# Attention scores as three one-pass products of rounded parts in 32-row tiles, in a pre-norm attention and ternary feed-forward block

## The chip, the cores and the metric

One core of one Trainium2 chip. The metric is the device time of the whole program in microseconds; the kernel before was run three times, and the median is compared.

## The reference

The input x is 4 sequences of 2048 rows of 512. Cut to what matters:

```
x = x + attn(layernorm(x))
x = x + ffn(layernorm(x))

def attn(x):                      # 16 heads of 32, window of 128 keys to each side
    q, k, v = x @ wq.T + bq, x @ wk.T + bk, x @ wv.T + bv
    scores = einsum('bhqd,bhkd->bhqk', q, k) * 32 ** -0.5 + window_bias
    return einsum('bhqk,bhkd->bhqd', softmax(scores), v) @ wo.T + bo

def ffn(x):
    w_scale = mean(abs(weight))
    q_weight = sign(weight) * (abs(weight) > 0.5 * w_scale)
    i_scale = max(abs(x)) / 127   # over all of x
    q_input = clip(round(x / i_scale), -128, 127)
    return q_input @ q_weight.T * w_scale * i_scale + bias
```

Since i_scale is a maximum over all rows, the feed-forward part can begin only when attention has ended.

## The kernel before

The 8192 rows are 64 blocks of 128, and four blocks are a chunk (CB = 4, 16 chunks). A chunk has 16 slots: slot s works on block q = s // 4 and head group g = s % 4, that is, four heads of 32 columns. Each engine's program is written out by hand in one `step` per chunk (half, phase); `steps` runs chunks 0, 1, a hardware loop of three rounds over chunks 2 to 13, and chunks 14 and 15. A sequence is four chunks (phase 0 to 3).

Per slot, in this order, PE does: `attend` (probabilities times v, of two slots ago, L994), `score` (L964, this slot), `turn` for heads 0 and 1 of the slot before (transposes of probabilities, L977), in slots 2 to 5 the transposes of one x block of the next chunk (L919), the first half of the slot's unit (L894 to L896), `turn` for heads 2 and 3 and of the spread sums (L977, L981), and the second half of the unit. A unit is a projection of 128 columns or rows by 512: the table PLAN gives slot 0 Q2, 1 Q3, 2 O, 3 to 5 V0 to V2, 6 O, 7 to 9 K0 to K2, 10 O, 11 K3, 12 V3, 13 Q0, 14 O, 15 Q1. K, Q and V units are for the next chunk. All units use one bank, pj, so a unit waits for unit_free of the one before; the engine that takes the result out of pj does so in the next slot. So K and Q results are taken out in slots 0, 1, 2, 8, 9, 10, 12 and 14, V results in 4, 5, 6, 13, O results in 3, 7, 11, 15.

Projections run as three products of float32r parts (`product`): high times high, low times high, high times low. Scores are one native float32 product per head and piece of the window:

```
last = nc.tensor.matmul(scores[h][:, at:at + hi - lo], queries_t[part, g, rows_q],
                        keys_t[part, g, lo:hi], start=(j == 0), stop=(j == len(pieces) - 1),
                        tile_position=(part.start, 0), skip_group_check=True)
```

The head's 32 rows of the contraction are a row tile of the array, and each head has a bank of its own. The window is 384 keys in a ring of eight blocks (keys_t). Where it wraps round the ring's end (block 3 of phase 1, block 0 of phase 2) it is two pieces; at the first and last block of a sequence it is 256 keys.

VectorE per slot: takes out O (`finish_out`, L676) or V (`finish`, L644), `normalise` (L751, after attend), `invert` (L734), `maximum` for heads 0 and 1 (L744, scores plus mask and minimum of the negative, after the scores), copy of turned head 1 (L730), `maximum` for heads 2 and 3, in slots 2 to 5 the low part of x (L632), copy of turned head 3, after an O unit the statistics of x1 (L685 to L689), in slots 8 to 11 statistics of x (L616, L619), in 12 to 15 the norm (L623). ACT per slot: takes out K or Q with its bias (`keep`, L518), the copies of turned heads 0 and 2 (L544), four exponentials (L551).

The last stage (from about 1606 us) reads x1 back from the output tensor in pairs of blocks (`load_y`), scales (ACT, L595), rounds (L845), transposes, copies the integers (ACT, L601), multiplies by the ternary weights (L1066), adds x1 (L851) and stores. Y_IN = 24 blocks are held, 16 of them in x1_early, loaded during the last chunk, and 8 in the ring of keys.

Of the kernel before, what the change touches and what calls it, by code (L numbers as in the profile page):

```python
# [17 lines left out]
F32 = mybir.dt.float32  # L18
F32R = mybir.dt.float32r
# [5 lines left out]
P = 128  # L25
# [10 lines left out]
CB = 4  # L36
# [5 lines left out]
SEQ_CHUNKS = SEQ // CHUNK  # L42
Y_IN = 24
Y_EARLY = 16
Y_OUT = 8
# [41 lines left out]
def preln_block_kernel(nc, x, wq, bq, wk, bk, wv, bv, wo, bo, wf, bf, out):  # L87
# [5 lines left out]
    with ctx:  # L93
# [16 lines left out]

        keys_t = sb("keys_t", [P, GROUPS, RING * P], F32)
        queries_t = sb("queries_t", [P, GROUPS, CHUNK], F32)

# [78 lines left out]
        unit_done = sem("unit_done")  # L192
        unit_high = sem("unit_high")
        x_turned = sem("x_turned")
        x_high = sem("x_high")
# [36 lines left out]
        def units(c, first, last):  # L232

            base = UNIT0 + c * len(FULL) + (1 if first else 0)
            return [(s, kind, i, base + j) for j, (s, kind, i) in enumerate(step_units(first, last))]

        def unit_in(c, first, last, s):
# [23 lines left out]
        def seen(phase, s):  # L261
# [3 lines left out]
            if s < 0:  # L265
# [12 lines left out]

        late = keys_t[:, :, :].rearrange("p g n -> p (g n)").rearrange("p (b n) -> p b n", n=D)
        y_in_pair = [x1_early[:, i:i + 2, :] for i in range(0, Y_EARLY, 2)]  # L280
        y_in_pair += [late[:, i:i + 2, :] for i in range(0, Y_IN - Y_EARLY, 2)]
        y_in = [y_in_pair[i // 2][:, i % 2, :] for i in range(Y_IN)]
# [7 lines left out]
                    for i in range(2) for j in range(2)]  # L290
        int_cols = [queries_t[:, i, :].bitcast(BF16)[:, 0:D] for i in range(GROUPS)]
        y_bank_t = [banks[i][:, 0:D // 2].bitcast(BF16) for i in range(Y_BANKS)]
# [20 lines left out]
        def _(sp):  # L313
# [31 lines left out]
            def step(c, half, first, last, phase):  # L345
                us = units(c, first, last)
                for s, kind, i, u in us:
# [7 lines left out]
                    if kind == "O":  # L355
# [151 lines left out]
        def _(act):  # L507
# [5 lines left out]
            def keep(kind, i, u, half, bank=pj):  # L513

                act.wait_ge(unit_done, u + 1)
                to, bias = ((queries_t[:, i, :], bias_q) if kind == "Q" else
                            (keys_t[:, i, half * CHUNK:(half + 1) * CHUNK], bias_k))
                nc.scalar.activation(to, bank[:, :], ACT.Identity, bias=bias[:, i:i + 1]).then_inc(unit_free, 1)  # L518

# [6 lines left out]
            for name in HEAD:  # L526
                if name[0] == "w":

                    for t in range(KT):
                        act.wait_ge(w_turned, r + 1)  # L530
                        nc.scalar.copy(w_hi[name[1]][:, t, :], scores[r % 4][:, :]).then_inc(w_high, 1)
                        r += 1
                    continue
                if name[0] == "X":
                    head_x(int(name[1:]), u, head_bank[u % 4])
                u += 1
            act.wait_ge(consts, N_CONST)
            act.wait_ge(b_loaded, 5 * 16)

# [48 lines left out]

            act.wait_ge(y_scaled, 2)

            def affine(b):
# [20 lines left out]
        def _(dve):  # L612
# [21 lines left out]

            def finish(kind, i, u, half, pj=pj):

                if kind in "QK":
                    dve.wait_ge(unit_done, u + 1)
                    to, bias = ((queries_t[:, i, :], bias_q) if kind == "Q" else
                                (keys_t[:, i, half * CHUNK:(half + 1) * CHUNK], bias_k))  # L640
                    nc.vector.tensor_scalar(to, pj[:, :], bias[:, i:i + 1], None, ALU.add).then_inc(unit_free, 1)
                elif kind == "V":
# [47 lines left out]

            r = u = hi = 0
            for name in HEAD:
# [19 lines left out]
                else:  # L712
                    finish(name[0], int(name[1:]), u, 0, head_bank[u % 4])
                u += 1
# [39 lines left out]
            def step(c, half, first, last, phase):  # L754
                for s in range(SLOTS):
# [119 lines left out]
        def _(pe):  # L875
# [79 lines left out]
            def score(n, c, q, g, half, phase, keys):  # L955
# [3 lines left out]
                rows_q = slice(q * P, (q + 1) * P)  # L959
                for h in range(HG):  # L960
                    pe.wait_ge(max_done, count((n - 1) * HG + h + 1))
                    part = slice(h * DH, (h + 1) * DH)
                    for j, (lo, hi, at) in enumerate(pieces):
                        last = nc.tensor.matmul(scores[h][:, at:at + hi - lo], queries_t[part, g, rows_q],  # L964
                                                keys_t[part, g, lo:hi], start=(j == 0), stop=(j == len(pieces) - 1),
                                                tile_position=(part.start, 0), skip_group_check=True)
                    last.then_inc(qk_done, 1)

# [137 lines left out]
```

## Time and profile before

| | us |
|---|---|
| median of 3 runs | 1705.06 (1703.74 to 1706.88) |
| the profiled execution | 1705.82 |
| its span | 1704.0 |
| PE busy | 1652.5 (97%) |
| PE weight loads busy | 1213.2 (71%) |
| DVE busy | 1257.1 (74%) |
| ACT busy | 1086.8 (64%) |
| POOL busy | 280.1 (16%) |

The span is what the profiler covers of the execution; the program's own time is 1.8 us longer. Busy shares are an average over the prologue (to about 50 us), 256 slots (to about 1588 us) and the last stage. PE is TensorE, DVE is VectorE, ACT ScalarE, POOL GpSimd. The granted TensorE clock was 0.992 of full speed over the span.

### The profile page before, as it was taken

How to read it: one execution, taken by the hardware profiler on the slowest of the kernel's cores; microseconds unless marked ns; L12 is line 12 of the kernel's file. 1: busy time of each engine (PE TensorE's matmuls, PEld its weight loads, DVE VectorE, ACT ScalarE, POOL GpSimd, SP SyncE). 2: the span in 40 equal slices, each digit the busy share in tenths (PEclk: the TensorE clock that was granted, in tenths of full speed). 3: DMA queues.
4: the chain of work that ended last, by engine and by line, in shares of the span. 5: the costliest groups of instructions: out<-in, count | busy, mean ns of one | idle time of the engine just before them, and what ended most of it. 6: DMA issues, size and time to landing. Idle time of an engine off the chain costs nothing.

```text
span 1704.0 us, 47154 instructions
## 1 busy us (share of the span) xinstructions
PE 1652.5 (97%) x15366; PEld 1213.2 (71%) x15377; DVE 1257.1 (74%) x3907; ACT 1086.8 (64%) x2955; POOL 280.1 (16%) x467
## 2 busy tenths in 40 slices
PE   7999999999999999999999999999999999997698
PEld 6677777777777777777777777777777777764454
DVE  5677777777777777777777777777777777677577
ACT  2566666666666666666666666666666666664497
POOL 1111111111211111111211111111211111111100
PEclk9999999999999999999999999999999999998799
DMA  5000101010100101010110101010010101012396
GB/s 173 26 27 26 51 14 51 27 45 20 51 26 26 45 22 51 26 39 26 40 38 27 39 28 51 26 39 26 27 51 26 40 27 51 21 44 75 109 378 249
DMA packets 48666, 93.09 MB, mean 55 GB/s; under 512 B 4512, under 2 KB 4512, under 8 KB 48416
## 3 DMA queue, kind: packets, MB, share of 16 engines
q1 hardware_dynamic: 48416, 89.93, 15.4%
q8 instruction: 135, 2.21, 0.5%
q14 instruction: 115, 0.94, 0.2%
HBM read 56.37 MB, written 33.55 MB: 53 GB/s over the span
## 4 chain that ended last, share of the span: by engine, by line
PE 95%; issue 2%; DVE 1%; DMA 1%; ACT 1%; POOL 0%; DVEq 0%; POOLq 0%; SPq 0%; ACTq 0%
PE bank L977 21%; PE bank L894 14%; PE bank L896 14%; PE bank L895 14%; PE bank L964 12%; PE bank L994 11%; PE bank L1066 3%; PE bank L981 2%; PE bank L919 2%; PE bank L1063 1%; PE bank L1056 1%; DMA probs<-in_L_attn_wk_dram 0%; PE bank L887 0%; ACT probs L551 0%; DMA probs<-in_L_attn_wq_dram 0%
## 5 line engine op out<-in xcount | busy, mean ns | idle before, releaser
L551 ACT ACTIVATE probs<-probs,neg_max 128x384 f32<-128x384 f32 (+1 forms) x1024 | 609.9, 599 | 15.9 <-DVE neg_max L744 15.8
L744 DVE CUSTOM_DVE_ANT_0 probs<-bank,mask 128x384 f32<-128x384 f32 (+1 forms) x1024 | 510.8, 536 | 119.2 <-PE bank L964 116.8
L544 ACT COPY probs_t<-bank 128x384 f32<-128x384 f32 (+1 forms) x512 | 238.3, 465 | 451.5 <-PE bank L977 445.8
L977 PEld LDWEIGHTS bank<-ident,probs 128*128 128x128 f32 x2944 | 332.4, 141 | 166.4 <-issue 126.8
L977 PE MATMUL bank<-ident,probs 128*128 128x128 f32 x2944 | 422.9, 278 | 6.4 <-DVE probs_t L730 3.1
L730 DVE COPY probs_t<-bank 128x384 f32<-128x384 f32 (+2 forms) x512 | 312.0, 609 | 79.5 <-PE bank L981 79.1
L470 POOL COPY spread<-inv_sum 128x128 f32<-128x128 f32 x256 | 74.5, 291 | 1165.6 <-DVE inv_sum L734 1121.5
L964 PE MATMUL bank<-keys_t,queries_t 32*128 32x384 f32 (+2 forms) x2304 | 233.0, 483 | 0.8 <-DVE v L644 0.8
L994 PE MATMUL bank<-probs_t,v 128*32 128x128 f32 x5888 | 215.1, 278 | 13.1 <-issue 7.4
L994 PEld LDWEIGHTS bank<-probs_t,v 128*32 128x32 f32 x5888 | 146.4, 110 | 104.5 <-issue 95.8
L551 ACT ACTIVATION_READ_ACCUMULATOR probs<-probs,neg_max 128x1 f32 x1024 | 195.1, 190 | 0.0
L751 DVE TENSOR_TENSOR att<-bank,probs_t 128x128 f32<-128x128 f32 x256 | 74.3, 290 | 114.2 <-PE bank L994 105.4
L964 PEld LDWEIGHTS bank<-keys_t,queries_t 32*128 32x128 f32 x2304 | 91.5, 184 | 52.3 <-issue 51.1
L894 PE MATMUL bank<-wo_hi,att_hi 128*128 128x512 f32 x256 | 112.7, 440 | 2.5 <-POOL att_lo L462 2.5
L894 PE MATMUL bank<-xt_hi,wq_hi 128*128 128x512 f32 x256 | 111.3, 435 | 0.1
L894 PE MATMUL bank<-xt_hi,wk_hi 128*128 128x512 f32 x256 | 111.1, 434 | 0.1
L894 PE MATMUL bank<-wv_hi,xt_hi 128*128 128x512 f32 x256 | 111.1, 434 | 0.0
L896 PE MATMUL bank<-wo_hi,att_lo 128*128 128x512 f32 x256 | 102.0, 399 | 0.0
L896 PE MATMUL bank<-xt_hi,wq_lo 128*128 128x512 f32 x256 | 101.1, 395 | 0.0
L896 PE MATMUL bank<-xt_hi,wk_lo 128*128 128x512 f32 x256 | 101.0, 395 | 0.0
L896 PE MATMUL bank<-wv_hi,xt_lo 128*128 128x512 f32 x256 | 100.9, 394 | 0.0
L895 PE MATMUL bank<-wo_lo,att_hi 128*128 128x512 f32 x256 | 100.8, 394 | 0.0
(114 smaller groups left out, 2278.8 us busy)
## 6 DMA issues: line engine op xcount, KB each, us to landing
x_in<-in_L_attn_x_dram SPq DMA_DIRECT2D x16, 1024.0 KB, 5.5
x_res<-in_L_attn_x_dram SPq DMA_DIRECT2D x64, 256.0 KB, 2.7
out_dram<-x_res SPq DMA_DIRECT2D x64, 256.0 KB, 2.0
out_dram<-v SPq DMA_DIRECT2D x32, 512.0 KB, 5.9
x_early<-out_dram SPq DMA_DIRECT2D x24, 512.0 KB, 5.1
keys_t<-out_dram SPq DMA_DIRECT2D x8, 512.0 KB, 6.0
probs<-in_L_attn_wk_dram SPq DMA_DIRECT2D x1, 1024.0 KB, 8.1
probs_t<-in_L_attn_wv_dram SPq DMA_DIRECT2D x1, 1024.0 KB, 10.6
```

The costliest lines, as they stand in the source:

```text
L470: nc.gpsimd.tensor_copy(spread[:, parity, :, :], inv_sum[:, parity, :].unsqueeze(2).to_broadcast([P, HG, DH])).then_inc(spread_done, 1)
L544: nc.scalar.copy(probs_t[:, parity, h * WIN + keys[0] * P:h * WIN + keys[1] * P], t_bank[0][:, keys[0] * P:keys[1] * P]).then_inc(out_even, 1)
L551: nc.scalar.activation(probs[:, j, cols], probs[:, j, cols], ACT.Exp, bias=neg_max[:, j:j + 1], scale=-1.0, accum_out=row_sum[:, j:j + 1]) ...
L730: nc.vector.tensor_copy(probs_t[:, parity, h * WIN + lo:h * WIN + hi], t_bank[1][:, lo:hi]).then_inc(out_odd, 1)
L744: nc.vector.tensor_tensor_reduce(out=probs[:, j, cols], in0=scores[h][:, cols], in1=mask[:, cols], scale=-SCALE, scalar=FAR, op0=ALU.add, ...
L751: nc.vector.tensor_tensor(att[:, block_parity, g, :], o_bank[:, g * P:(g + 1) * P], probs_t[:, parity, HG * WIN:PT_W], ALU.mult).then_inc( ...
L894: nc.tensor.matmul(dst, stat_hi(t), mov_hi(t), start=(t == 0), stop=False)
L895: nc.tensor.matmul(dst, stat_hi(t), mov_lo(t), start=False, stop=False)
L896: last = nc.tensor.matmul(dst, stat_lo(t), mov_hi(t), start=False, stop=(t == KT - 1))
L964: last = nc.tensor.matmul(scores[h][:, at:at + hi - lo], queries_t[part, g, rows_q], keys_t[part, g, lo:hi], start=(j == 0), stop=(j == le ...
L977: last = nc.tensor.transpose(t_bank[h % 2][:, j * P:(j + 1) * P], probs[:, parity * HG + h, j * P:(j + 1) * P], ident[:, :])
L994: last = nc.tensor.matmul(o_bank[h * DH:(h + 1) * DH, g * P:(g + 1) * P], v[:, k, col:col + DH], probs_t[:, parity, h * WIN + j * P:h * WI ...
```

## The change

Keys and queries are kept as a high part (float32r, rounded by ACT) and a low part (float32r, what VectorE computes as pj plus bias minus high part). The score of a head is then high times high, low query times high key, high query times low key, in one bank, the first product of all four heads before the second of all four. The bank pj is released by VectorE for K and Q units too; ACT's copy counts on a new semaphore, kq_high. In the last stage 16 blocks are held in place of 24: 6 in x1_early, 4 in x_in and 6 in probs, which is free only after the last transposes; the integers that were in queries_t lie in x_res, so ACT also waits for the x1 stores.

```diff
-Y_IN = 24
-Y_EARLY = 16
+Y_IN = 16
+Y_EARLY = 6
...
-        keys_t = sb("keys_t", [P, GROUPS, RING * P], F32)
-        queries_t = sb("queries_t", [P, GROUPS, CHUNK], F32)
+        keys_hi = sb("keys_hi", [P, GROUPS, RING * P], F32R)
+        keys_lo = sb("keys_lo", [P, GROUPS, RING * P], F32R)
+        queries_hi = sb("queries_hi", [P, GROUPS, CHUNK], F32R)
+        queries_lo = sb("queries_lo", [P, GROUPS, CHUNK], F32R)
...
-        late = keys_t[:, :, :].rearrange("p g n -> p (g n)").rearrange("p (b n) -> p b n", n=D)
+        late = probs[:, :, :].rearrange("p a b -> p (a b)").rearrange("p (b n) -> p b n", n=D)
...
-                            for p in range(q * Y_EARLY // 2 // CB, (q + 1) * Y_EARLY // 2 // CB):
+                            for p in ([q] if q < CB - 1 else range(CB - 1, (Y_EARLY + CB) // 2)):
                                 load_y(p)
...
-            sp.wait_ge(qk_done, BLOCKS * HEADS)
-            for p in range(Y_EARLY // 2, Y_IN // 2):
+            sp.wait_ge(turned, BLOCKS * HEADS)
+            for p in range((Y_EARLY + CB) // 2, Y_IN // 2):
                 load_y(p)
...
             def keep(kind, i, u, half, bank=pj):
 
                 act.wait_ge(unit_done, u + 1)
...
-                nc.scalar.activation(to, bank[:, :], ACT.Identity, bias=bias[:, i:i + 1]).then_inc(unit_free, 1)
+                nc.scalar.activation(to, bank[:, :], ACT.Identity, bias=bias[:, i:i + 1]).then_inc(kq_high, 1)
...
             act.wait_ge(y_scaled, 2)
+            for i in range(2):
+                act.wait_ge(x1_stored[i], 16 * BLOCKS // 2)
...
-            def finish(kind, i, u, half, pj=pj):
+            def finish(kind, i, u, half, kq=None, pj=pj):
 
                 if kind in "QK":
+                    dve.wait_ge(kq_high, kq + 1)
...
+                    nc.vector.scalar_tensor_tensor(out=lo_t, in0=pj[:, :], scalar=bias[:, i:i + 1], in1=hi_t.bitcast(F32),
+                                                   op0=ALU.add, op1=ALU.subtract).then_inc(unit_free, 1)
...
                     if has_previous:
                         invert(n - 1, 1 - parity)
+                    if done and done[0] in "KQ":
+                        finish(*done, 1 - half, kq_before(c, s - 1))
                     maximum(n, parity, 0, keys)
...
+                for k, (queries, keys_part) in enumerate(((queries_hi, keys_hi), (queries_lo, keys_hi), (queries_hi, keys_lo))):
+                    for h in range(HG):
+                        if k == 0:
+                            pe.wait_ge(max_done, count((n - 1) * HG + h + 1))
+                        part = slice(h * DH, (h + 1) * DH)
+                        for j, (lo, hi, at) in enumerate(pieces):
+                            last = nc.tensor.matmul(scores[h][:, at:at + hi - lo], queries[part, g, rows_q],
+                                                    keys_part[part, g, lo:hi], start=(k == 0 and j == 0),
+                                                    stop=(k == 2 and j == len(pieces) - 1),
+                                                    tile_position=(part.start, 0), skip_group_check=True)
+                        if k == 2:
+                            last.then_inc(qk_done, 1)
```

On PE, a slot with the window in one piece, from attend to the start of a Q unit. Before:

```order
L994 MATMUL bank<-probs_t,v 32x128 x11
L964 MATMUL bank<-keys_t,queries_t 128x384 [waits max_done] x4
L977 MATMUL bank<-ident,probs 128x128 [waits out_even,exp_done]
L977 MATMUL bank<-ident,probs 128x128 x2
L977 MATMUL bank<-ident,probs 128x128 [waits out_odd,exp_done]
L977 MATMUL bank<-ident,probs 128x128 x2
L894 MATMUL bank<-xt_hi,wq_hi 128x512 [waits unit_free]
```

The same place in the changed kernel:

```order
L1020 MATMUL bank<-probs_t,v 32x128 x11
L988 MATMUL bank<-keys_hi,queries_hi 128x384 [waits max_done] x4
L988 MATMUL bank<-keys_hi,queries_lo 128x384 x4
L988 MATMUL bank<-keys_lo,queries_hi 128x384 x4
L1003 MATMUL bank<-ident,probs 128x128 [waits out_even,exp_done]
L1003 MATMUL bank<-ident,probs 128x128 x2
L1003 MATMUL bank<-ident,probs 128x128 [waits out_odd,exp_done]
L1003 MATMUL bank<-ident,probs 128x128 x2
L916 MATMUL bank<-xt_hi,wq_hi 128x512 [waits unit_free]
```

Four native products have become twelve; the rest, and its waits, stand as they did.

On DVE, the beginning of a slot that takes out a K unit. Before, it goes from `invert` (L734) straight to the first `maximum`:

```order
L751 TENSOR_TENSOR att<-bank,probs_t 128x128 [waits out_odd,pv_done]
L734 RECIPROCAL inv_sum<-row_sum 128x4 [waits exp_done]
L744 ISA probs,neg_max<-bank,mask 128x384 [waits qk_done,turned]
L744 ISA neg_max 128x1
L744 ISA probs,neg_max<-bank,mask 128x384 [waits qk_done,turned]
```

In the changed kernel:

```order
L771 TENSOR_TENSOR att<-bank,probs_t 128x128 [waits out_odd,pv_done]
L754 RECIPROCAL inv_sum<-row_sum 128x4 [waits exp_done]
L659 SCALAR_TENSOR_TENSOR keys_lo<-bank,bias_k,keys_hi 128x512 [waits kq_high]
L764 ISA probs,neg_max<-bank,mask 128x384 [waits qk_done,turned]
L764 ISA neg_max 128x1
L764 ISA probs,neg_max<-bank,mask 128x384 [waits qk_done,turned]
```

The low part stands between them; it counts unit_free, on which the PE row with that wait hangs.

## Rows read from the trace of the kernel before

**Rows 1.** The page's chain that ended last, shares by engine.
```profile
PE 95%; issue 2%; DVE 1%; DMA 1%; ACT 1%; POOL 0%; DVEq 0%; POOLq 0%; SPq 0%; ACTq 0%
```
**Rows 2.** Timeline of PE, slot 8 of chunk 5: start us, duration us, instruction, count.
```profile
575.24 0.86 PE L994 MATMUL bank<-probs_t,v 128*32 128x128 f32 x24
576.03 0.93 PE L964 MATMUL bank<-keys_t,queries_t 32*128 32x384 f32 x8
576.89 0.87 PE L977 MATMUL bank<-ident,probs 128*128 128x128 f32 x6
577.52 0.47 PE L894 MATMUL bank<-xt_hi,wk_hi 128*128 128x512 f32 x1
...
581.24 0.86 PE L994 MATMUL bank<-probs_t,v 128*32 128x128 f32 x24
```
**Rows 3.** Timeline of ACT and DVE in the same slot.
```profile
575.35 0.69 ACT L518 ACTIVATE keys_t<-bank,bias_k 128x512 f32<-128x512 f32 x1
...
576.26 0.29 DVE L751 TENSOR_TENSOR att<-bank,probs_t 128x128 f32<-128x128 f32 x1 [0.34 <-PE bank L994]
576.47 0.17 DVE L734 RECIPROCAL inv_sum<-row_sum 128x4 f32<-128x4 f32 x1
577.16 0.56 DVE L744 CUSTOM_DVE_ANT_0 probs<-bank,mask 128x384 f32<-128x384 f32 x1 [0.52 <-PE bank L964]
```
**Rows 4.** Timeline of PE and DVE, slot 1 of chunk 4, at a sequence's edge.
```profile
437.79 0.72 PE L964 MATMUL bank<-keys_t,queries_t 32*128 32x256 f32 x8
438.44 0.66 PE L977 MATMUL bank<-ident,probs 128*128 128x128 f32 x4
438.86 0.47 PE L894 MATMUL bank<-xt_hi,wq_hi 128*128 128x512 f32 x1
...
438.23 0.17 DVE L734 RECIPROCAL inv_sum<-row_sum 128x4 f32<-128x4 f32 x1
```
**Rows 5.** Timeline of PE, two float32r products of a projection unit in turn.
```profile
616.30 0.39 PE L896 MATMUL bank<-wo_hi,att_lo 128*128 128x512 f32 x1
616.53 0.40 PE L894 MATMUL bank<-wo_hi,att_hi 128*128 128x512 f32 x1
```
**Rows 6.** Timeline, first slot of chunk 10: window in two pieces, at a loop end.
```profile
1012.09 0.96 PE L964 MATMUL bank<-keys_t,queries_t 32*128 32x128 f32 x16
1012.98 0.88 PE L977 MATMUL bank<-ident,probs 128*128 128x128 f32 x6
...
1014.09 0.17 DVE L734 RECIPROCAL inv_sum<-row_sum 128x4 f32<-128x4 f32 x1
```
**Rows 7.** Groups by form (busy us, mean ns); then DVE and PE in the timeline.
```profile
L851 DVE SCALAR_TENSOR_TENSOR v<-bank,small,x_early 128x512 f32<-128x512 f32 x48 | 36.1, 752 | 17.8 <-PE bank L1066 17.8
...
1590.06 0.69 DVE L730 COPY probs_t<-bank 128x512 f32<-128x512 f32 x1 [0.70 <-PE bank L981]
1590.82 0.41 PEld L994 LDWEIGHTS bank<-probs_t,v 128*32 128x32 f32 x16 [1.04 <-issue]
```
**Rows 8.** Timeline of DVE and PE, slot 12 of chunk 5 (start 599.24).
```profile
600.97 0.17 DVE L734 RECIPROCAL inv_sum<-row_sum 128x4 f32<-128x4 f32 x1
601.18 0.56 DVE L744 CUSTOM_DVE_ANT_0 probs<-bank,mask 128x384 f32<-128x384 f32 x1
...
601.55 0.47 PE L894 MATMUL bank<-wv_hi,xt_hi 128*128 128x512 f32 x1
```
**Rows 9.** Timeline of DVE and PE, slot 0 of chunk 4, a new sequence.
```profile
433.38 0.17 DVE L734 RECIPROCAL inv_sum<-row_sum 128x4 f32<-128x4 f32 x1
...
433.71 0.47 PE L894 MATMUL bank<-xt_hi,wq_hi 128*128 128x512 f32 x1
```
**Rows 10.** Last stage: ACT's first affine; its integer copies by form; DMA issues.
```profile
1606.54 0.81 ACT L595 ACTIVATE probs_t<-x_early,y_offset,q_scale 128x512 f32<-128x512 f32 x1 [14.04 <-DVE y_offset L837]
...
L601 ACT COPY queries_t<-bank 128x512 bf16<-128x512 bf16 x64 | 37.4, 584 | 8.9 <-PE bank L1056 3.8
...
x_early<-out_dram SPq DMA_DIRECT2D x24, 512.0 KB, 5.1
```

More of the change, by code:

```diff
@@ L193, in preln_block_kernel @@
         unit_high = sem("unit_high")
+        kq_high = sem("kq_high")
         x_turned = sem("x_turned")
@@ L235, in units, with kq_before @@
             return [(s, kind, i, base + j) for j, (s, kind, i) in enumerate(step_units(first, last))]
+        KQ0 = sum(u[0] in "KQ" for u in HEAD_START)
+        KQ_FULL = sum(k in "KQ" for _, k, _ in FULL)
+        def kq_before(c, s):
+            return KQ0 + c * KQ_FULL + (sum(k in "KQ" and t < s for t, k, _ in FULL) if s >= 0 else -1)
         def unit_in(c, first, last, s):
@@ L277, in preln_block_kernel @@
         wf_stage = x_in
-        late = keys_t[:, :, :].rearrange("p g n -> p (g n)").rearrange("p (b n) -> p b n", n=D)
-        y_in_pair = [x1_early[:, i:i + 2, :] for i in range(0, Y_EARLY, 2)]
-        y_in_pair += [late[:, i:i + 2, :] for i in range(0, Y_IN - Y_EARLY, 2)]
+        late = probs[:, :, :].rearrange("p a b -> p (a b)").rearrange("p (b n) -> p b n", n=D)
+        y_in_pair = [home[:, i:i + 2, :] for home, n in ((x1_early, Y_EARLY), (x_in, CB), (late, Y_IN - Y_EARLY - CB))
+                     for i in range(0, n, 2)]
         y_in = [y_in_pair[i // 2][:, i % 2, :] for i in range(Y_IN)]
@@ L290, in preln_block_kernel @@
                     for i in range(2) for j in range(2)]
-        int_cols = [queries_t[:, i, :].bitcast(BF16)[:, 0:D] for i in range(GROUPS)]
+        int_cols = [x_res[:, i, :].bitcast(BF16)[:, j * D:(j + 1) * D] for i in range(2) for j in range(2)]
         y_bank_t = [banks[i][:, 0:D // 2].bitcast(BF16) for i in range(Y_BANKS)]
@@ L515, in keep @@
                 act.wait_ge(unit_done, u + 1)
-                to, bias = ((queries_t[:, i, :], bias_q) if kind == "Q" else
-                            (keys_t[:, i, half * CHUNK:(half + 1) * CHUNK], bias_k))
-                nc.scalar.activation(to, bank[:, :], ACT.Identity, bias=bias[:, i:i + 1]).then_inc(unit_free, 1)
+                to, bias = ((queries_hi[:, i, :], bias_q) if kind == "Q" else
+                            (keys_hi[:, i, half * CHUNK:(half + 1) * CHUNK], bias_k))
+                nc.scalar.activation(to, bank[:, :], ACT.Identity, bias=bias[:, i:i + 1]).then_inc(kq_high, 1)
             def x_split(c, i):
@@ L535, in _ @@
                     head_x(int(name[1:]), u, head_bank[u % 4])
+                elif name[0] in "KQ":
+                    if name == "K0":
+                        act.wait_ge(b_loaded, 5 * 16)
+                    keep(name[0], int(name[1:]), u, 0, head_bank[u % 4])
                 u += 1
             act.wait_ge(consts, N_CONST)
-            act.wait_ge(b_loaded, 5 * 16)
             def copy_even(n, parity, h, keys):
@@ L633, in x_rest @@
                                         xt_hi[:, :, i * P:(i + 1) * P].bitcast(F32), ALU.subtract).then_inc(done, 1)
-            def finish(kind, i, u, half, pj=pj):
+            def finish(kind, i, u, half, kq=None, pj=pj):
                 if kind in "QK":
[L638 to L641, printed above, removed]
+                    dve.wait_ge(kq_high, kq + 1)
+                    if kind == "Q":
+                        hi_t, lo_t, bias = queries_hi[:, i, :], queries_lo[:, i, :], bias_q
+                    else:
+                        cols = slice(half * CHUNK, (half + 1) * CHUNK)
+                        hi_t, lo_t, bias = keys_hi[:, i, cols], keys_lo[:, i, cols], bias_k
+                    nc.vector.scalar_tensor_tensor(out=lo_t, in0=pj[:, :], scalar=bias[:, i:i + 1], in1=hi_t.bitcast(F32),
+                                                   op0=ALU.add, op1=ALU.subtract).then_inc(unit_free, 1)
                 elif kind == "V":
@@ L689, in x1_stats @@
                 nc.vector.bn_aggr(stat[:, 0:2], bn_x1[:, parity, :]).then_inc(x1_done, 1)
-            r = u = hi = 0
+            r = u = hi = kq = 0
             for name in HEAD:
@@ L712, in _ @@
                 else:
-                    finish(name[0], int(name[1:]), u, 0, head_bank[u % 4])
+                    finish(name[0], int(name[1:]), u, 0, kq, head_bank[u % 4])
+                    kq += name[0] in "KQ"
                 u += 1
@@ L959, in score @@
                 rows_q = slice(q * P, (q + 1) * P)
[L960 to L967, printed above, removed]
+                for k, (queries, keys_part) in enumerate(((queries_hi, keys_hi), (queries_lo, keys_hi), (queries_hi, keys_lo))):
[10 more added lines that the diff above has]
+                            last.then_inc(qk_done, 1)
             def turn(n, parity, h, keys):
```

## The prediction

> **What bounds the kernel now.** I read the chain of waits first: 95% of the span lies on PE [rows 1]. So I laid one slot out by the timeline. The kernel is a row of 256 slots, one for each block of 128 queries and group of four heads. In a plain slot [rows 2] PE starts the attend products at 575.24, the score products at 576.03 (0.79 later), the first transposes at 576.89 (0.86), the first half of the slot's projection unit at 577.52 (0.63), and the next slot at 581.24: 6.00 us. Nearly every inner slot has these steps to 0.01 us. Slots 2 to 5 of a chunk are 0.43 longer, since the x transposes lie between the first transposes and the unit. PE never waits there, so score time saved is saved outright, until something else comes last.
>
> What could come last is the release of bank pj, which the next unit overwrites. The other engines in that slot [rows 3]: ACT copies the finished K unit out of pj, 575.35 to 576.04, and that alone releases it now, 1.5 us ahead of need. VectorE runs normalise at 576.26, the reciprocal at 576.47, and its first maximum at 577.16, when the scores are there. It cannot start normalise sooner: it waits for this slot's attend products.
>
> **The score stage.** A native stage takes 0.86 with 384 keys [rows 2] and 0.65 with 256 at an edge of a sequence, 437.79 to 438.44 [rows 4]. So 128 keys cost 0.21 in four passes, 384 cost 0.64, and 0.22 is fixed (filling, draining, first weight load). Four tiles in turn would make that 0.64 four times, and the eight records of the stage end within 0.93 [rows 2], so the row tiles run side by side. A rounded product of 512 columns on the full array follows its neighbour by 0.23 [rows 5]; by that row 384 columns take 0.17, by a quarter of the native stream 0.16. Three products are 0.48 to 0.52: the new stage is 0.22 + 0.51 = 0.73. **Saving 0.13** in a one-piece slot (bounds 0.10 and 0.16) and two thirds of it, 0.09, with 256 keys.
>
> In 32 slots the window wraps round the ring and comes in pieces of 256 and 128 columns, 0.89 now, 1012.09 to 1012.98 [rows 6]. There are then 24 products and 24 weight loads. No row has a rounded product of 128 columns. From below it takes one pass, but no less than a 128-column weight load, about the 0.11 by which native transposes follow each other (0.63 for six [rows 2]); from above, the four passes of the native one, 0.21. I take 0.11, since the rounded rows of 512 columns are plainly one pass: 3 x (0.12 + 0.11) + 0.22 = 0.91, so no saving. The other end makes 1.20 and is a rival.
>
> A rule of the Trainium skill stands against this term. In "TensorE: Matmul & The Clock Gate", section "Measured speedup vs the span model", four row tiles of 512 columns give 3.07 times the speed and not four. With it a round is 4 x 0.17 / 3.07 = 0.22, the stage about 0.89, and the saving gone. This case's native stage, whose 128 further keys cost 0.21 for all four heads, speaks for four times.
>
> **The new subtraction on VectorE.** Every K and Q unit (8 of 16 in a chunk) is now copied by ACT as the high part, and VectorE then takes pj plus bias minus high part as the low part; only that frees pj. It stands behind the reciprocal and ahead of the first maximum. The nearest row, a scalar_tensor_tensor of 128x512 from a bank, takes 752 ns [rows 7]. An operation follows the reciprocal by 0.21, 600.97 to 601.18 [rows 8]. From the end of a VectorE copy, 1590.06 + 0.69, to the weight load that it releases, 1590.82, pass 0.07 [rows 7], and a product's record follows its load by about 0.02. So the low part makes the unit start 0.21 + 0.75 + 0.09 = **1.05 after the reciprocal**.
>
> - *Plain K and Q slots* (1, 8, 9, 10, 14): 576.47 + 1.05 = 577.52. The unit started at 577.52 [rows 2]. The saving of the score stage becomes a wait for pj, and the slot stays at 6.00: **nothing gained, nothing lost**.
> - *Slot 12* (K3). Slot 11 leaves VectorE behind: with the statistics of x1 and of x on it, it comes to the reciprocal of slot 12 only at 600.97 [rows 8], 1.73 after the slot's start against 1.23 in a plain one [rows 3]. The low part would free pj for 602.02, and the unit started at 601.55: +0.47, in chunks 0 to 13. In the three of them that end a sequence the score stage is 0.21 shorter and PE stands ready sooner: +0.68. 11 x 0.47 + 3 x 0.68 = **+7.2**.
> - *Edge slots*. Products and transposes are shorter there, VectorE's new operation isn't: 438.23 + 1.05 = 439.28 against 438.86, +0.42 [rows 4]; six such places (slot 14 before and slot 1 after a sequence boundary), **+2.5**. At slot 0 of a new sequence VectorE comes late from slot 15: 433.38 + 1.05 = 434.43 against 433.71, +0.72 [rows 9]; three, **+2.2**.
> - *Slot 0 elsewhere*: VectorE is less than 0.1 late from slot 15, by the lag of slot 12 less its statistics of x; ten, +0.7.
> - *Loop ends*. At the two back edges VectorE resumes later than PE: 1014.09 + 1.05 = 1015.14 against 1012.98 + 0.63 = 1013.61 [rows 6]. PE's 1.5 are partly a wait that it had anyway behind the unit. I take 1 each, **+2**, between 0 and 1.5.
> - *First chunk*, slots 1 and 2, short slots like the edge ones: +1, an estimate from those.
>
> Behind the low part the first maximum starts about 0.2 later than now, and with it ACT's exponentials. Their consumers are the transposes of the next slot, over 2 us later, and the copy between them waits for PE as before, so that is hidden. If that slack were gone, it would cost those 0.2 in each of some 100 slots.
>
> **Where the saving counts.** Slots 3 to 7, 11, 13 and 15 (behind V and O units) and slot 2 (x transposes give cover) keep it: 28 one-piece slots per sequence of four chunks, 112, of which I count 108, as some in the last chunk are not bound by PE: 108 x 0.13 = **-14.0**. With 12 at the edges, 12 x 0.09: **-1.1**. Two-piece slots: 0.
>
> **Prologue and last stage.** In the head four banks rotate, so one more operation behind a unit is covered. In the last stage ACT sets the pace: affine 0.81 plus the copy of integers 0.58 make 1.39 us of a block [rows 10]. Sixteen blocks held are 22 us ahead of need, and a pair lands in 5.1 [rows 10]. The six late blocks are now loaded after the last transposes, first used ten blocks into the stage. The new wait of ACT for the x1 stores lies within its wait of 14.04 for y_offset [rows 10]: the last store goes out before the statistics on which y_offset rests are made. Both cost 0. If this cover were gone, each would cost one landing, 5 us at most.
>
> **Sum**: -14.0 - 1.1 + 7.2 + 2.5 + 2.2 + 0.7 + 2 + 1 = +0.5. The profiled execution took 1705.82 (span 1704.0), 0.8 above the median shown; against it 1706.3, against the median 1705.6. I give **1706**. Bounds of this case: saving 0.16 makes -3.5 more; a low part of 0.69 like a two-operand subtraction -4; saving 0.10 makes +3.5; the allowances +-2. That is 1699 to 1712.
>
> **Rivals.**
> 1. *Rounded pieces of 128 columns run four passes* (slower). 1.20 against 0.89, +0.31 in 16 two-piece slots behind V, O or x, in 8 plain K and Q ones where PE is then later than pj, and about 0.25 in 2 more: +8, **1714**. For it: nothing in the trace but the native 0.21; against it: the one-pass pace of 512. It decides from about 0.13 per piece on. Chance 0.28.
> 2. *The low part is covered* (faster): VectorE gets to it early enough or takes much less than 0.75. Then one-piece slots save 0.13 everywhere (190) and the 30 edge ones 0.09, and all pluses fall away: -27, **1678**. Against it: normalise ahead of it waits for attend, which fixes its start. It needs 0.15 less on a chain read to 0.03. Chance 0.10.
> 3. *Row tiles overlap less in one-pass products*, or these run more than one pass. At a stage of 0.90 the relieved slots lose 0.04 instead of gaining 0.13, the plain ones lose 0.03: +21, **1727**; without overlap (12 x 0.17 + 0.22 = 2.26) it is over +300. This is also the case in which the change doesn't do what it says. It decides from a round of 0.21. The speedup of the skill's page "TensorE: Matmul & The Clock Gate" named above would lead here. Chance 0.07.
>
> **How the numbers follow.** Forecast 0.55, rivals 0.28, 0.10, 0.07. Under and over 0.2%, 3.4 us, is what a measurement of this kernel can tell from no change. Of the forecast's 0.55, 0.35 lie within that, 0.10 below and 0.10 above. Faster 0.10 + 0.10 = 0.20; same 0.35; slower 0.10 + 0.28 + 0.07 = 0.45. The range must take in rival 1 and may leave out 2 and 3 (0.17): 1698 to 1718.
>
> **What would show it.** Right: score stages of about 0.73; slots 6, 7, 11 of 5.87; slots 8, 9, 10, 14 still 6.00 with PE's first unit product released by VectorE's keys_lo or queries_lo; slot 12 near 6.5; slots with two pieces at 0.9; the last stage at 1.39 per block. Wrong: 1.2 in two-piece stages (rival 1), K and Q slots of 5.87 (rival 2), a stage of 0.9 in one piece (rival 3), or a wait of PE on ACT's exponentials, which nothing here allows for.

## The result, and the profile after

| | before | after |
|---|---|---|
| median, us | 1704.5 (1703.74 to 1706.88, 4 runs) | 1690.54 (1688.26 to 1691.75, 4 runs) |
| the profiled execution | 1705.82 | 1690.3 |
| its span | 1704.0 | 1688.5 |

The ratio is 0.9913 with a 95% interval of 0.9901 to 0.9925: the change makes the kernel faster by 0.9%. The forecast was 1706 with a range of 1698 to 1718; the time lies 7.5 us below the range. The profiled execution lost 15.5 us of span where the sum had +0.5.

The page's shares of the chain that ended last, kernel after (compare [rows 1]):

```profile
PE 91%; DVE 4%; issue 3%; DMA 1%; ACT 1%; POOL 0%; DVEq 0%; POOLq 0%; SPq 0%; ACTq 0%
```

Four per cent now lie on VectorE. Timeline of all engines, slot 8 of chunk 5, kernel after (start us, duration us; compare [rows 2, 3]):

```profile
571.25 0.86 PE L1020 MATMUL bank<-probs_t,v 128*32 128x128 f32 x24
571.36 0.69 ACT L528 ACTIVATE keys_hi<-bank,bias_k 128x512 fp32r<-128x512 f32 x1
...
572.04 0.45 PE L988 MATMUL bank<-keys_hi,queries_hi 32*128 32x384 f32 x4
...
572.27 0.29 DVE L771 TENSOR_TENSOR att<-bank,probs_t 128x128 f32<-128x128 f32 x1 [0.34 <-PE bank L1020]
572.32 0.34 PE L988 MATMUL bank<-keys_hi,queries_lo 32*128 32x384 f32 x4
...
572.48 0.17 DVE L754 RECIPROCAL inv_sum<-row_sum 128x4 f32<-128x4 f32 x1
572.50 0.34 PE L988 MATMUL bank<-keys_lo,queries_hi 32*128 32x384 f32 x4
572.57 0.72 DVE L659 SCALAR_TENSOR_TENSOR keys_lo<-bank,bias_k,keys_hi 128x512 fp32r<-128x512 f32 x1
...
572.77 0.87 PE L1003 MATMUL bank<-ident,probs 128*128 128x128 f32 x6
...
573.21 0.55 DVE L764 CUSTOM_DVE_ANT_0 probs<-bank,mask 128x384 f32<-128x384 f32 x1
...
573.38 0.19 PEld L916 LDWEIGHTS bank<-xt_hi,wk_hi 128*128 128x128 f32 x1
573.40 0.48 PE L916 MATMUL bank<-xt_hi,wk_hi 128*128 128x512 f32 x1
```

The score stage takes 0.73 (572.04 to 572.77), as forecast. The decisive part is VectorE's. The low part starts 0.09 after the reciprocal, not 0.21; it takes 0.72, not 0.75; and it is over at 573.29, 0.09 before the weight load that needs pj. That load bears no wait. Where it is truly late, the load follows the end by 0.05 (below), so some 0.04 of cover are left. The slot is 5.87 instead of 6.00, although the forecast had it at 6.00.

Slot 12 of chunk 5, and slot 1 of chunk 4 at an edge (compare [rows 4, 8]):

```profile
596.46 0.17 DVE L754 RECIPROCAL inv_sum<-row_sum 128x4 f32<-128x4 f32 x1
...
596.54 0.72 DVE L659 SCALAR_TENSOR_TENSOR keys_lo<-bank,bias_k,keys_hi 128x512 fp32r<-128x512 f32 x1
...
597.31 0.19 PEld L916 LDWEIGHTS bank<-wv_hi,xt_hi 128*128 128x128 f32 x1 [0.32 <-DVE keys_lo L659]
597.31 0.50 PE L916 MATMUL bank<-wv_hi,xt_hi 128*128 128x512 f32 x1
```
```profile
436.33 0.17 DVE L754 RECIPROCAL inv_sum<-row_sum 128x4 f32<-128x4 f32 x1
436.41 0.72 DVE L659 SCALAR_TENSOR_TENSOR queries_lo<-bank,bias_q,queries_hi 128x512 fp32r<-128x512 f32 x1
...
437.19 0.19 PEld L916 LDWEIGHTS bank<-xt_hi,wq_hi 128*128 128x128 f32 x1 [0.32 <-DVE queries_lo L659]
```

Here the brackets name the new release, where the forecast had put it. The unit starts 0.85 and 0.86 after the reciprocal, in place of 1.05. The same is true at the loop end (queries_lo at 1006.78 behind a reciprocal at 1006.70, the load at 1007.55), where the window is in two pieces (compare [rows 6]):

```profile
1004.83 0.51 PE L988 MATMUL bank<-keys_hi,queries_hi 32*128 32x128 f32 x8
1005.16 0.41 PE L988 MATMUL bank<-keys_hi,queries_lo 32*128 32x128 f32 x8
1005.39 0.41 PE L988 MATMUL bank<-keys_lo,queries_hi 32*128 32x128 f32 x8
1005.73 0.76 PE L1003 MATMUL bank<-ident,probs 128*128 128x128 f32 x5
```

That stage is 0.90 (1004.83 to 1005.73), against 0.91 forecast. The whole as lengths of slots, each from one start of attend on PE to the next, summed by kind over the profiled executions (the four columns are the difference to before, us, in sum; "0.20 put back" is the second experiment below):

| slots | count | forecast | after | 0.20 put back | low part ahead of normalise |
|---|---|---|---|---|---|
| one piece, behind V, O or x | 105 | -14.0 | -14.2 | -14.0 | -14.2 |
| plain K and Q | 60 | 0 | **-8.0** | -0.6 | -8.0 |
| slot 12 | 15 | +7.2 | +5.1 | +8.3 | +1.2 |
| edge K and Q | 6 | +2.5 | +1.6 | +2.5 | +0.1 |
| slot 0 of a new sequence | 3 | +2.2 | +1.7 | +2.2 | +0.9 |
| slot 0 elsewhere | 7 | +0.7 | -0.7 | +0.4 | -0.9 |
| other edges | 12 | -1.1 | -1.1 | -1.0 | -0.1 |
| two pieces | 20 | 0 | -0.2 | -0.1 | -0.1 |
| loop ends | 8 | +2 | +1.5 | +1.7 | +0.7 |

What is left of the 15.5 lies in the first chunk (+2.1), the last chunk (-2.0) and behind the slots (-1.4). The last two are not shown to come from the change: in the profiles of the ten kernels below they go from +1.4 to -4.9 and from 0.0 to -2.2, also among those that share the changed kernel's last stage.

### The profile page after: what moved, and what is told of

Same layout as the page of the kernel before. It is cut to its first block, busy times and chain, and to the rows that moved or that the text cites. A ratio compares the mean times of both kernels' runs of the same rounds, so it can differ in the third digit from the quotient of the medians.

```text
span 1688.5 us, 49684 instructions
## 1 busy us (share of the span) xinstructions
PE 1631.6 (97%) x16518; PEld 1255.9 (74%) x16529; DVE 1324.8 (78%) x4029; ACT 1098.2 (65%) x2961; POOL 280.8 (17%) x467
## 4 chain that ended last, share of the span: by engine, by line
PE 91%; DVE 4%; issue 3%; DMA 1%; ACT 1%; POOL 0%; DVEq 0%; POOLq 0%; SPq 0%; ACTq 0%
PE bank L1003 20%; PE bank L916 14%; PE bank L918 14%; PE bank L917 13%; PE bank L1020 11%; PE bank L988 10%; PE bank L1092 3%; PE bank L1007 2%; PE bank L941 2%; PE bank L1089 1%; PE bank L1082 1%; DVE bn_x L704 1%; DVE keys_lo L659 1%; DVE queries_lo L659 1%; DMA probs<-in_L_attn_wk_dram 0%
## 5 line engine op out<-in xcount | busy, mean ns | idle before, releaser
L988 PE MATMUL bank<-keys_hi,queries_hi 32*128 32x384 f32 (+2 forms) x1152 | 114.7, 405 | 0.8 <-DVE v L663 0.8
L917 PE MATMUL bank<-wv_lo,xt_hi 128*128 128x512 f32 x256 | 100.4, 392 | 0.0
```

The source lines that it names most:

```text
L917: nc.tensor.matmul(dst, stat_hi(t), mov_lo(t), start=False, stop=False)
```

## The experiments

Each kernel's time is compared with runs of the kernel before on the same chip.

**1. A further hold of VectorE ahead of the low part.** `hold` is a step in the engine's queue that counts a semaphore of its own and waits for none; it stands in the kernel ahead of each maximum, behind the maximum's two waits.

```diff
                     if done and done[0] in "KQ":
+                        hold(dve)
                         finish(*done, 1 - half, kq_before(c, s - 1))
```

> Theory A: of the 0.21 us that the forecast put between the reciprocal and the low part, 0.12 belongs to the counting step (hold) that stands ahead of each maximum and waits for the reciprocal's end; the low part has none and starts 0.09 behind the reciprocal. With hold ahead of the low part too it starts 0.21 behind it, the slack of 0.04 in plain K and Q slots is gone, and PE waits 0.08 in some 67 of them and 0.12 more in some 30 that wait already: 1690.5 + 9 = 1699, plain K and Q slots 5.95. Rival B: the lag depends on the kind of operation that follows, and hold costs nothing: 1690.5, slots 5.87.

1695.79 us (1694.79 to 1697.94), ratio 0.995 [0.9933, 0.9966]: between the two. Timeline of VectorE, slot 8 of chunk 4, this kernel:

```profile
475.73 0.17 DVE L754 RECIPROCAL inv_sum<-row_sum 128x4 f32<-128x4 f32 x1
475.85 0.75 DVE L659 SCALAR_TENSOR_TENSOR keys_lo<-bank,bias_k,keys_hi 128x512 fp32r<-128x512 f32 x1
```

The hold moves the low part from 0.09 to 0.12 behind the reciprocal, and it takes 0.75. So a hold in this place costs 0.03 and not 0.12; what it costs ahead of a maximum, behind two waits, this run does not tell. Being 0.06 later in all costs 0.02 in 45 of the 48 plain slots of the loop, which agrees with a cover of 0.04. The other three, slot 9 of chunks 4, 8 and 12, are 0.28 over before, by an idle stretch of VectorE that nothing in the trace explains ("issue"):

```profile
481.62 0.17 DVE L754 RECIPROCAL inv_sum<-row_sum 128x4 f32<-128x4 f32 x1
...
482.09 0.75 DVE L659 SCALAR_TENSOR_TENSOR keys_lo<-bank,bias_k,keys_hi 128x512 fp32r<-128x512 f32 x1 [0.30 <-issue]
```

**2. The forecast's 0.20 put back**, by two small copies that nobody reads.

```diff
                     if done and done[0] in "KQ":
+                        nc.vector.tensor_copy(spare[:, :], minus_half[:, :])
+                        nc.vector.tensor_copy(spare2[:, :], minus_half[:, :])
                         finish(*done, 1 - half, kq_before(c, s - 1))
```

> Two copies of four columns stand between the reciprocal and the low part. Theory A (bank pj is what comes last behind K and Q units, with 0.04 us of slack in a plain slot): the low part ends 0.15 to 0.2 later, plain K and Q slots go from 5.87 to 6.00 or 6.03, slot 12 from 6.34 to 6.5, in all +12 to +17: 1703 to 1708, what was forecast for the change. Rival B (PE waits for something else in slot 12 and the plain slots have real cover): under +4, 1690 to 1694.

1703.77 us (1702.42 to 1707.47), ratio 0.9993 [0.9984, 1.0003], span 1703.0. Timeline, slot 8 of chunk 5:

```profile
576.76 0.17 DVE L756 RECIPROCAL inv_sum<-row_sum 128x4 f32<-128x4 f32 x1
...
576.84 0.14 DVE L791 COPY spare<-minus_half 128x4 f32<-128x4 f32 x1
576.89 0.16 DVE L792 COPY spare<-minus_half 128x4 f32<-128x4 f32 x1
576.96 0.74 DVE L661 SCALAR_TENSOR_TENSOR keys_lo<-bank,bias_k,keys_hi 128x512 fp32r<-128x512 f32 x1
...
577.76 0.19 PEld L920 LDWEIGHTS bank<-xt_hi,wk_hi 128*128 128x128 f32 x1
```

With the low part 0.20 behind the reciprocal, nearly every term of the forecast is there (the table's third column), and the whole gain is gone. So a low part 0.11 us later, behind two copies of four numbers per partition, is worth 13 us. The agreement in the plain slots is in part luck. In the loop 42 of 48 are 0.02 under before, six are 0.30 over it by an "issue" gap as above, and the 12 outside the loop (chunks 0, 1 and 14) keep 0.12. Outside the loop normalise starts 0.93 after the slot's start, inside 1.02, so there even the forecast's 1.05 would have let the slot keep 0.09 of the 0.13, which the forecast, read in chunk 5, left out. Timeline of the kernel before, slot 8 of chunk 14, which starts at 1446.02:

```profile
1446.95 0.29 DVE L751 TENSOR_TENSOR att<-bank,probs_t 128x128 f32<-128x128 f32 x1 [0.25 <-PE bank L994]
1447.16 0.17 DVE L734 RECIPROCAL inv_sum<-row_sum 128x4 f32<-128x4 f32 x1
```

**3. The low part ahead of normalise.**

```diff
+                    if done and done[0] in "KQ":
+                        finish(*done, 1 - half, kq_before(c, s - 1))
                     if not (first and s < 2):
                         normalise(n - 2, parity, (s - 2) % GROUPS, ((s - 2) // GROUPS) % 2)
                     if has_previous:
                         invert(n - 1, 1 - parity)
-                    if done and done[0] in "KQ":
-                        finish(*done, 1 - half, kq_before(c, s - 1))
```

> The low part is moved ahead of normalise and the reciprocal. Theory A: it starts when ACT's copy has ended, 0.86 after the slot's start, and frees pj at 1.63, ahead of the unit in a plain slot; in slot 12 it no longer stands behind normalise and the reciprocal, so the wait of 0.43 falls to 0.1 or 0.2, in edge slots from 0.33 to 0.1: -8, 1682. Normalise comes up to 0.5 later, for which nothing waits within the slot. Rival: the later normalise delays attend's successor or the low part's place delays the maximum so much that PE waits for the exponentials: over 1690.

1684.12 us (1682.5 to 1685.11), ratio 0.9875 [0.9859, 0.9892], another 6 us. Timeline of slot 12 of chunk 5 (start 593.09):

```profile
594.61 0.75 DVE L659 SCALAR_TENSOR_TENSOR keys_lo<-bank,bias_k,keys_hi 128x512 fp32r<-128x512 f32 x1
594.73 0.87 PE L1003 MATMUL bank<-ident,probs 128*128 128x128 f32 x6
...
595.28 0.28 DVE L771 TENSOR_TENSOR att<-bank,probs_t 128x128 f32<-128x128 f32 x1
...
595.48 0.17 DVE L754 RECIPROCAL inv_sum<-row_sum 128x4 f32<-128x4 f32 x1
...
595.56 0.53 DVE L764 CUSTOM_DVE_ANT_0 probs<-bank,mask 128x384 f32<-128x384 f32 x1
```

The slot is down to 6.07, as the low part no longer waits for attend and normalise. The price is small: at a sequence's start slot 2 takes 5.83 against 5.49. Its transposes of x write the bank that normalise reads, and wait for normalise, which is later now: in chunk 4 they begin at 440.98, and normalise runs from 440.56 to 440.84. The last line, a maximum only 0.08 behind the reciprocal, bears on where the forecast's 0.21 came from, below.

**4. No low part in the slots.** ACT releases pj again, and the high products run three times.

```diff
-            def keep(kind, i, u, half, bank=pj):
+            def keep(kind, i, u, half, bank=pj, count_on=kq_high):
...
-                        keep(*done, 1 - half)
+                        keep(*done, 1 - half, pj, unit_free)
...
-                    if done and done[0] in "KQ":
-                        finish(*done, 1 - half, kq_before(c, s - 1))
```

> In the slots VectorE computes no low part, ACT frees bank pj as before the change, and the three products all take the high parts (the low parts are left out of the scores). This is the score stage alone. Theory A: PE never waits for pj: slot 12 5.87, edge slots 5.04, and 1690.5 less the waits (15 x 0.43 + 6 x 0.33 + 3 x 0.63 + some 3 at the loop ends and in the first chunk) = 1677. Rival B (PE's waits in slot 12 have another cause than the low part): little under 1690.

1677.59 us (1676.51 to 1679.91), ratio 0.9844 [0.9828, 0.986]. That is the change without its new operation: the low part costs 13 us on the path as it stands, and rival 2's 1678 was the right figure for its full cover.

**5. Two products in place of three.**

```diff
-                for k, (queries, keys_part) in enumerate(((queries_hi, keys_hi), (queries_lo, keys_hi), (queries_hi, keys_lo))):
+                for k, (queries, keys_part) in enumerate(((queries_hi, keys_hi), (queries_lo, keys_hi))):
```

> The third product (high query with low key) is left out of the scores; the low parts are still computed. Theory A: the stage falls by one pass of 384 columns, 0.73 to 0.56, and slots behind V and O units from 5.87 to 5.70; but in plain K and Q slots the low part then comes last, with 0.04 of slack to use up, and they fall only to 5.83. 120 x 0.17 + 67 x 0.04 + about 2 at the edges: 1690.5 - 25 = 1666. Rival B (K and Q slots have more cover than 0.04): all slots 5.70, 1690.5 - 32 = 1658.

1660.23 us (1656.76 to 1663.34), ratio 0.9733 [0.9713, 0.9753]. The stage is 0.56, so a product of all four heads is worth 0.17 and the fixed part 0.22, as worked out ahead. Slots behind V and O save the full 0.17 (5.70), plain K and Q slots only 0.03 to 0.06 (5.81 to 5.84): the low part comes last in them now. Timeline, slot 8 of chunk 5:

```profile
562.20 0.72 DVE L659 SCALAR_TENSOR_TENSOR keys_lo<-bank,bias_k,keys_hi 128x512 fp32r<-128x512 f32 x1
...
562.97 0.19 PEld L916 LDWEIGHTS bank<-xt_hi,wk_hi 128*128 128x128 f32 x1
```

That is the theory of a nearly used-up cover, slot by slot. The total is lower than it gave, because the stages in two pieces (0.24 less each) and the last chunk gained as well, which its sum had left out.

**6. One native product of the high parts**, the low parts still computed, so that the old stage stands beside VectorE's new work.

```diff
-                                                    keys_part[part, g, lo:hi], start=(k == 0 and j == 0),
+                                                keys_hi[part, g, lo:hi].bitcast(F32), start=(j == 0), stop=(j == len(pieces) - 1),
```

> The scores are one native product of the high parts (the low parts are computed, but left out of the scores), all else is as in the changed kernel: the price of the low part without the gain of the products. Theory A: stage 0.86 as before; plain K and Q slots 6.00, as the slack there is 0.17; slot 12 about 0.3 over before, edges 0.24, slot 0 of a sequence 0.55, loop ends and first chunk 3: 1704.5 + 10 = 1714. Rival: the low part costs nothing with the native stage: 1704.5.

1714.67 us (1714.35 to 1715.47), ratio 1.0055 [1.0038, 1.0072]. The stage is 0.86 again and plain slots are 6.00. So the low part alone costs 9 us over the kernel before on the same chip, and the three one-pass products give back 23. In the profile its slots cost 12.5 (slot 12 +5.2, edges and slot 0 of a sequence +3.3, loop ends +1.8, first chunk +2.3), and the last chunk, which differs from kernel to kernel, takes 3.6 back.

**7. The twelve products head by head.**

```diff
-                for k, (queries, keys_part) in enumerate(((queries_hi, keys_hi), (queries_lo, keys_hi), (queries_hi, keys_lo))):
-                    for h in range(HG):
-                        if k == 0:
-                            pe.wait_ge(max_done, count((n - 1) * HG + h + 1))
+                for h in range(HG):
+                    pe.wait_ge(max_done, count((n - 1) * HG + h + 1))
+                    for k, (queries, keys_part) in enumerate(((queries_hi, keys_hi), (queries_lo, keys_hi), (queries_hi, keys_lo))):
```

> The twelve products head by head, the three of a head in a row, in place of product by product. If each row tile works off its own products and runs ahead of the others, as the native ones (two records per head) did, the stage stays at 0.73 and the time at 1690.5. If the array takes products in order, a head's second waits for its first and the heads no longer lie side by side: 12 x 0.16 + 0.22 = 2.1 per stage, over 1990. In between: the stage grows by what is issued late.

1721.94 us (1718.49 to 1722.8), ratio 1.0089 [1.0073, 1.0106]. With the window in one piece the order hardly matters, the stage is 0.75. In two pieces it is 1.70 to 1.91 against 0.85 to 0.90. That is 0.8 to 1.0 more in 32 slots, some 27 us, which with 0.02 more in the others makes up the loss. PE, slot 12 of chunk 5, the first products and the transposes behind the last of them:

```profile
602.48 0.44 PE L987 MATMUL bank<-keys_hi,queries_hi 32*128 32x256 f32 x2
...
604.18 0.87 PE L1001 MATMUL bank<-ident,probs 128*128 128x128 f32 x6
```

Why 12 products by head still run side by side and 24 do not was not tried; that only a few instructions ahead can be started on another row tile would fit, but is only argued.

**8. The shorter ring of the last stage in the kernel before.**

```diff
-Y_IN = 24
-Y_EARLY = 16
+Y_IN = 16
+Y_EARLY = 8
```

> The kernel before with 16 blocks held for the last stage in place of 24 (8 early), nothing else. Theory: ACT sets the pace of the last stage at 1.39 us a block and 16 blocks are 22 us ahead, so 1704.5, within 0.1%. Rival: part of the 1.3 us by which the last stage became shorter with the change comes from the smaller ring: 1703. Other rival: a load comes late: over 1706.

1705.42 us (1704.25 to 1708.6), ratio 1.0 [0.9991, 1.001]. Fewer blocks held cost nothing and bring nothing, so what the changed kernel is shorter behind the slots does not come from their number.

**9. Statistics of x moved from slot 11 into slot 10**, which takes work off VectorE ahead of slot 12.

```diff
-                        block_stats(s - 8, c + 2)
+                        for i in {8: (0,), 9: (1,), 10: (2, 3), 11: ()}[s]:
+                            block_stats(i, c + 2)
```

> The changed kernel, with the statistics of x that stood in slot 11 moved into slot 10, which has two then. Theory A: slot 12 waits because the statistics of x1 and of x in slot 11 bring VectorE to its reciprocal 0.5 late; with 0.92 less there it comes as in a plain slot, and slot 12 falls from 6.34 to 5.87 (5.99 with two pieces), at a sequence's end from 6.32 to 6.0. 12 x 0.45 + 3 x 0.3: 1690.5 - 6 = 1684. Slots 10 and 11 stay at 5.87, since the O result is taken out 0.2 ahead of need. Rival: the wait only moves to slot 11, where the O result comes late: 1688 to 1691.

1681.8 us (1679.51 to 1685.4), ratio 0.9871 [0.9852, 0.9889]. Timeline, slot 12 of chunk 5 (start 591.17):

```profile
592.40 0.17 DVE L754 RECIPROCAL inv_sum<-row_sum 128x4 f32<-128x4 f32 x1
...
592.48 0.72 DVE L659 SCALAR_TENSOR_TENSOR keys_lo<-bank,bias_k,keys_hi 128x512 fp32r<-128x512 f32 x1
...
593.41 0.19 PEld L917 LDWEIGHTS bank<-wv_hi,xt_hi 128*128 128x128 f32 x1
```

The reciprocal is 1.23 after the start, as in a plain slot, and the load waits for nothing: slot 12 goes from +0.29 to -0.10 in the 12 full ones, 6.2 us in all with the three edges; the rest of the profile's gain is in the first chunk (1.5, below), the last (2.4) and behind the slots (0.8), and is not shown to come from the edit. Slot 10, with twice the statistics, stays at 5.87.

**10. Experiments 3 and 9 together**: both diffs.

> Both: the low part ahead of normalise, and the statistics of slot 11 in slot 10. Theory A: of the waits for pj only about 0.1 in some edge slots and those at the loop ends and in the first chunk are left: 1684.1 less 12 x 0.15 and 3 x 0.3 = 1681.5. Rival: slot 12's rest in the kernel with the low part first has another cause: 1684.

1680.71 us (1678.6 to 1683.97), ratio 0.986 [0.9841, 0.9879]. By its slots it gains 2.5 at edges, slots 0, slot 12 and loop ends over experiment 9, and in the profiled execution the first chunk takes 1.5 back (below). The two cannot be told apart by their medians, but either beats both the kernel before and the changed one, and only 3 us are left to the kernel without a low part.

## Why the prediction was wrong

**The step that failed** is the sentence "So the low part makes the unit start 0.21 + 0.75 + 0.09 = 1.05 after the reciprocal". The runs show 0.85: 0.09 of spacing, 0.72 of work, and 0.04 to 0.05 from its end to the weight load, with which the product begins. The price of the operation was 0.03 off and the release 0.04; the spacing was 0.12 off. The 0.21 of [rows 8] lies between a reciprocal and a maximum, and the forecast gave it to an operation of another kind, with other steps ahead of it in the queue. Every low part of the changed kernel starts 0.08 to 0.09 behind its reciprocal.

Why the maximum stands 0.21 behind is a question of its own. It does wait for the scores in a plain slot: there it starts at 577.16, 0.27 after the transposes that follow the score stage, and a bracket names PE [rows 2, 3]. But that is not what made the 0.21. Slot 12 of chunk 3 in the kernel before, at a sequence's end, where the score stage is short:

```profile
412.11 0.88 PE L977 MATMUL bank<-ident,probs 128*128 128x128 f32 x6
...
412.41 0.17 DVE L734 RECIPROCAL inv_sum<-row_sum 128x4 f32<-128x4 f32 x1
...
412.61 0.42 DVE L744 CUSTOM_DVE_ANT_0 probs<-bank,mask 128x256 f32<-128x256 f32 x1
```

The maximum starts 0.50 after the transposes, so its scores are old, and it still stands 0.20 behind the reciprocal, as it does in 11 of the first 14 slots 12. In slot 12 of experiment 3 and slot 11 of experiment 9, where the scores are old too, it stands 0.08 behind. Slot 11 of chunk 5, experiment 9:

```profile
586.65 0.69 DVE L695 CUSTOM_DVE_ANT_0 x_res<-bank,x_res 128x512 f32<-128x512 f32 x1
...
587.47 0.17 DVE L754 RECIPROCAL inv_sum<-row_sum 128x4 f32<-128x4 f32 x1
...
587.55 0.53 DVE L764 CUSTOM_DVE_ANT_0 probs<-bank,mask 128x384 f32<-128x384 f32 x1
```

The difference that the traces show is what ran ahead: an operation of about 0.7 us here (the O result; in experiment 3 the low part of 0.75), only short ones in slot 12 before. That the maximum's waits and its hold pass in the queue while a long operation runs, and take 0.12 of their own behind short ones, would fit all these rows, but no run tests it. What is shown is that the 0.21 is no spacing of the low part. An ordinary spacing stood in the trace before too: the timeline of VectorE, slot 12 of chunk 5, kernel before, has

```profile
599.75 0.17 DVE L689 BATCH_NORM_AGGREGATE x_stat<-bn_x 128x2 f32<-128x6 f32 x1
599.84 0.66 DVE L616 BATCH_NORM_STATS2 bn<-x_in 128x6 f32<-128x512 f32 x1
```

**What hung on it.** The "nothing gained" of the plain K and Q slots, -8.0 measured; that term was mis-sized from a mechanism that is right, as experiments 2 and 5 show from either side. The same 0.2 made slot 12, the edges and slot 0 too dear, by 4.9 together. It was one number, read once and used in some 90 places, and the bounds of the range varied the low part's duration, never the spacing. That is why the range did not hold.

**Point by point.** The score stage was right: 0.73, a saving of 0.13, fixed part 0.22 (experiments 5 and 6). The row tiles run side by side; by the figure of the Trainium skill in "TensorE: Matmul & The Clock Gate" (section "Measured speedup vs the span model"), 3.07 times and not four, the stage would be 0.89, an estimate. The measured 0.73 speaks against using it for these products, and rival 3 falls. The two-piece stages were right, 0.85 to 0.90 against 0.91: rounded pieces of 128 columns run at the pace of one pass, where four passes would have made 1.20, and rival 1 falls. The relieved slots were right, -14.2 against -14.0. That the low part would set the unit's start in slot 12, at edges and at loop ends was right, each time too dear. Rival 2 was half true: the plain slots are covered, by 0.04, the others not. It was given 0.10 because the chain was called "read to 0.03"; it was not. The last stage cost nothing, as forecast (experiment 8 for the number of blocks; ACT's new wait for the stores shows in no row, its first affine waits 13.16 for y_offset against 14.04 in [rows 10]). Waits of PE's transposes on exponentials did not grow (10 of them, 5.2 us in the whole profile, against 12 and 5.9 before).

**The first chunk** cost 2.1, not 1. 1.5 of it is one slot, slot 3, at 7.03 in place of 5.57. Windows of the kernel after and of experiment 9, chunk 0 (columns: stretch and its length, busy time and count of PE, PEld, DVE, ACT and POOL, then the granted clock):

```profile
64.30:67.30 3.00, 2.99 (x37) 2.58 (x37) 1.67 (x8) 1.05 (x5) 0.30 (x1) 0.64 0.02 5
67.30:71.30 4.00, 4.00 (x19) 3.09 (x17) 1.84 (x6) 2.45 (x8) 0.00 (x0) 0.84 0.00 0
```
```profile
64.50:67.30 2.80, 2.79 (x40) 2.34 (x41) 1.76 (x10) 1.37 (x6) 0.30 (x1) 1.00 0.00 0
67.30:70.00 2.70, 2.70 (x17) 1.99 (x15) 1.58 (x6) 2.03 (x8) 0.00 (x0) 1.00 0.00 0
```

PE's granted clock falls towards its lower level of 1.2 GHz for a few microseconds, behind an idle 1.34 us of PE. That idle time is in the kernel before as well, and in experiment 9, with the clock at 1.00 both times, so it does not decide alone. The long slot (6.96 to 7.16) is in the profiles of the changed kernel and of experiments 2, 3, 5, 6 and 10, the short one (5.48 to 5.57) in those of before and of 1, 4, 7, 8 and 9. No part of the change sorts them. The clock also differs between executions of one kernel: experiment 9 took 1679.51 and 1680.56 us at a mean of 0.994 and 1683.04 and 1685.40 at 0.990. So the fall can belong to the execution and not to the kernel; what decides is open, and each profile's total carries that 1.5.

**Open** are also: the 2.0 us of the last chunk, of which its slots at PE's pace explain a part, and the 1.4 behind it, both within what these stages differ by from kernel to kernel.

## What to carry to other kernels

The time from one instruction to the next in a trace belongs to that pair: to what the second one waits for, to the steps ahead of it in the queue, and to what ran before both. Before such a spacing is given to another operation, look when the second one's inputs were ready, and read it in several places and from a pair with the same waits. When a term is a small difference of two chains and stands in dozens of slots, vary every link of the chain for the range, not the longest one. And put an operation that frees a shared bank as early in its engine's queue as its inputs allow, or take other work out ahead of it: here either was worth about 6 us by the lengths of the slots, and both together about 9.

## What the hardware showed that was not expected

- VectorE starts the low part 0.08 to 0.09 after the start of a reciprocal on four columns (0.17 long), and 0.12 with a `hold` between them in the loop. The maximum, which has two waits and a hold ahead of it, starts 0.08 behind the same reciprocal where an operation of 0.7 us ran shortly before, and 0.20 where only short ones did.
- At one or two fixed places of the loop's body VectorE idles 0.2 to 0.3 us with nothing to wait for ("issue"); which slot it hits moves with each instruction added ahead (slot 9 in one chunk of each round in experiment 1, slot 8 of one chunk and slot 9 of the next in experiment 2), and on a path with no cover it costs its length.
- Row tiles fed in product order run 24 rounded products in 0.85 in slot 12 of chunk 5; the same 24 by head take 1.70.
- Outside the hardware loop, an operation of VectorE that waits for attend comes 0.09 sooner in the slot than inside it (normalise at 0.93 after the start against 1.02).
